# Moving the operand steps of the next head within a unit of masked attention

## The diff under test

Four constants move. The copy of the next unit's thresholds stands behind tile 6 and not 13; VectorE's step 1 behind tile 10 and not 11; ScalarE's middle copy behind the compare of tile 15, its last of the unit, and not behind that of 13; VectorE's step 2 behind tile 15 and not 14. Step 0 and the high copy stay where they were. The number and the shapes of the instructions are the same.

```diff
-THR_AT, HIGH_AT, MIDDLE_AT, BUILD_AT = 13, 10, 13, (4, 11, 14)
+THR_AT, HIGH_AT, MIDDLE_AT, BUILD_AT = 6, 10, 15, (4, 10, 15)
```

## The computation

```python
def attention(x, adj, W, a1, a2, H):          # both layers, cut to what matters
    seq = (x @ W).reshape(N, H, D // H)
    e = leaky_relu((seq @ a1)[:, :, None] + (seq @ a2)[:, None, :], 0.2)
    att = softmax(where(adj > 0, e, -inf))    # per head, N x N
    return att @ seq
x = layernorm(x + elu(attention(x, adj, ..., H=16) @ W_out + b_out))
x = layernorm(x + mlp(elu(attention(x, adj, ..., H=8))))
```

## The kernel as it stood

| what | value |
|---|---|
| median of 3 runs | 1112.08 us (1111.46 to 1112.79) |
| the profiled execution's own time | 1112.85 us |
| its span | 1111.0 us |
| TensorE (PE) busy | 1055.1 us (95%) |
| VectorE (DVE) busy | 922.7 us (83%) |
| ScalarE (ACT) busy | 824.5 us (74%) |
| mean granted TensorE clock | 0.994 |
| DMA | 70.63 MB, mean 64 GB/s |

### Profiler output for the unedited kernel

The page is one execution under the profiler, slowest core; times in us unless marked ns, Lnnn a source line. Parts: engine busy times, 40 slices in busy tenths (PEclk is TensorE's granted clock), DMA queues, the critical chain, the costliest instruction groups (busy, mean ns, idle before and its releaser), DMA issues.

```text
span 1111.0 us, 32613 instructions
## 1 busy us (share of the span) xinstructions
PE 1055.1 (95%) x13096; PEld 907.5 (82%) x13096; DVE 922.7 (83%) x1834; ACT 824.5 (74%) x691; POOL 1.6 (0%) x8
## 2 busy tenths in 40 slices
PE   5979999999999999999999998999999999999996
PEld 2439999999999999999654448999998999999442
DVE  3867999999999999999788137998997899978676
ACT  1159999999999999998154349878886888894551
POOL 0000000000000000000000000000000000000000
PEclk9989999999999999999999999999999999999999
DMA  8871111100011111110411012001000010000412
GB/s 339 338 302 40 40 40 40 40 30 29 29 37 37 40 40 40 40 41 2 134 58 76 38 41 77 21 21 40 21 21 22 26 35 21 20 21 30 123 68 84
DMA packets 21127, 70.63 MB, mean 64 GB/s; under 512 B 2848, under 2 KB 3744, under 8 KB 16384
## 3 DMA queue, kind: packets, MB, share of 16 engines
q1 hardware_dynamic: 20992, 68.66, 17.0%
HBM read 60.07 MB, written 8.59 MB: 62 GB/s over the span
## 4 chain that ended last, share of the span: by engine, by line
PE 69%; DVE 17%; issue 7%; ACT 4%; DMA 2%; DVEq 1%; SPq 0%; ACTq 0%; POOL 0%
PE psum L1049 41%; PE psum L1041 6%; PE psum L1012 6%; DVE arena L738 5%; PE psum L1118 4%; DVE num L760 4%; PE psum L1045 3%; ACT steps L451 3%; PE psum L1182 2%; PE psum L1159 2%; DVE step_v L710 2%; PE psum L1083 2%; DVE arena L750 1%; DMA arena<-adjT 1%; DMA feat<-xT 1%
## 5 line engine op out<-in xcount | busy, mean ns | idle before, releaser
L451 ACT ACTIVATE steps<-arena,thr_unit 128x1024 uint8<-128x1024 f32 (+1 forms) x464 | 668.4, 1517 | 11.0 <-DVE arena L738 9.4
L1049 PE MATMUL psum<-arena 128*128 128x100 bf16 (+1 forms) x9216 | 634.1, 225 | 23.4 <-DVE arena L738 12.1
L1049 PEld LDWEIGHTS psum<-arena 128*128 128x128 fp8e4 x9216 | 597.1, 97 | 29.3 <-issue 28.9
L738 DVE SCALAR_TENSOR_TENSOR arena<-steps,near 128x256 uint32<-128x256 uint32 (+1 forms) x464 | 247.7, 539 | 35.9 <-ACT steps L451 31.6
L1041 PE MATMUL psum<-arena 128*128 128x200 bf16 x1536 | 235.9, 249 | 7.2 <-DVE arena L702 7.2
L1045 PE MATMUL psum<-arena,near 128*128 128x100 bf16 x1536 | 223.5, 208 | 0.0
L750 DVE TENSOR_SCALAR arena<-arena 128x256 uint32<-128x256 uint32 (+1 forms) x416 | 142.4, 342 | 31.7 <-DVE arena L738 21.8
L1041 PEld LDWEIGHTS psum<-arena 128*128 128x128 fp8e4 x1536 | 150.0, 98 | 8.1 <-issue 8.0
L1045 PEld LDWEIGHTS psum<-arena,near 128*128 128x128 fp8e4 x1536 | 149.5, 97 | 0.0
L760 DVE TENSOR_REDUCE num<-psum 128x132 f32<-128x396 f32 (+1 forms) x256 | 126.7, 560 | 7.2 <-PE psum L1049 4.7
L1012 PE MATMUL psum<-w_proj,feat 128*128 128x512 f32 x256 | 114.8, 603 | 12.0 <-DMA feat<-xT 11.4
(11 more groups left out here) (76 smaller groups left out, 516.1 us busy)
## 6 DMA issues: line engine op xcount, KB each, us to landing
arena<-adjT SPq DMA_DIRECT2D x16, 1024.0 KB, 10.8
arena<-rows SPq DMA_DIRECT2D x16, 1024.0 KB, 5.0
arena<-rows SPq DMA_DIRECT2D x16, 512.0 KB, 3.8
feat<-xT SPq DMA_DIRECT2D x4, 1024.0 KB, 12.0
arena<-x SPq DMA_DIRECT2D x16, 256.0 KB, 2.7
x_keep<-arena SPq DMA_DIRECT2D x16, 256.0 KB, 2.0
arena<-x_keep SPq DMA_DIRECT2D x16, 256.0 KB, 2.7
out<-arena SPq DMA_DIRECT2D x16, 256.0 KB, 2.1
```

The costliest lines, as they stand in the source:

```text
L451: nc.scalar.activation(steps[:, lay.step_slot[use], 0:lay.W], row(lay, s % 2), ACT.Identity, bias=thr_unit[:, s % 2, 0, t:t + 1], scale=BIG)\
L738: nc.vector.scalar_tensor_tensor(out=masks(lay, slot, 0).bitcast(u32), in0=src.bitcast(u32), scalar=SIGNS, in1=near(lay, s, t).bitcast(u32 ...
L1049: last = nc.tensor.matmul(bank_out(lay, it, m, m + 1), masks(lay, t % MASK_SLOTS, m)[:, at], src[:, m, :], start=(first and m == 0), stop= ...
```

## On the chip

Run time went down by 0.74%.

The changed kernel takes 1104.59 us (median of 6 runs, 1103.36 to 1105.66); the kernel before took 1113.39 us (6 runs, 1111.46 to 1114.11) beside it. The ratio is 0.9926 with a 95% interval of 0.9916 to 0.9937: 8 to 9 us faster, a little over half of the 15 us that were forecast, and 0.6 us outside the range of 1093 to 1104 us. Part of that 0.6 us is the kernel before, which took 1.3 us more beside the changed kernel than the 1112.08 us from which the forecast was subtracted.

The account below looks back on a forecast made before the run. L0's period was taken as set by ScalarE's middle copy, then by VectorE at about 27.5 us. Saving 1.0 us a unit over some 15 units gave 1112 - 15 = 1097 us, range 1093 to 1104 us.

Parts of the forecast that it names:

- the ring: L0: ScalarE's 26.8 us of work plus 1.7 us of wait for VectorE's step 1 make the 28.5 us period.
- costs nothing new: Threshold copy at tile 6: no added cost, and ScalarE runs into the next unit without asking VectorE; no gain priced.
- the change removes no work: L0 unit: the engines' work stays; ScalarE's 1.92 us compare of tile 15 fills its 1.7 us wait.
- VectorE's floor: L0: VectorE then sets the period, 28.45 us less 0.97 us of waits, about 27.5; gain 1.0 us a unit.
- TensorE's wait for the last mask: L0, last block of a unit: step 2 no longer stands ahead of mask 15, for which TensorE waits 0.87 us.
- the wait before the middle copy should go: L0, ScalarE: its 1.7 us wait a unit for step 1 should go, leaving a floor of 26.8 us.
- Layer 1: TensorE is busy 366.8 of 370 us, hiding ScalarE's wait; at most a fraction of the 3 idle us expected.

## Review

### Why the prediction was right in direction and wrong in size

**The main cause of the outcome.** In the kernel before, layer 0 (L0) ran in a ring of waits: ScalarE's middle copy waited for VectorE's step 1, and VectorE's masks of tiles 1 and 2 of the next unit waited for ScalarE's compares, which stood behind that copy. The change opened the ring, which was worth 1.08 us a unit, and put 0.48 us a unit back into VectorE, which had become the engine that sets the period. The unit went from 28.48 to 27.88 us. With VectorE's steps 1 and 2 put back behind tiles 11 and 14, and the other two moves kept, the unit took 27.40 us and the kernel 1099.18 us (ratio to before 0.9869, interval 0.9853 to 0.9886), against 1104.59 us (0.9926, interval 0.9916 to 0.9937) with all four moves. So the later middle copy and the earlier threshold copy together gain about 14.6 us, and the moves of steps 1 and 2 give 5 to 6 us of it back.

**Right: ScalarE's middle copy closed the ring.** The forecast said that ScalarE's 26.8 us of work and 1.7 us of wait for step 1 were the 28.5 us period, and that a compare would fit in the wait. In the changed kernel VectorE never waits for a compare in steady L0 units; 13.6 us of such waits are gone. The later middle copy leads out of the ring only together with the early threshold copy: with that copy back behind tile 13, ScalarE waited 2.0 us a unit for it, the unit took 28.71 us and the kernel 1115.72 us, slower than before (ratio 1.0016, interval 1.0006 to 1.0026). The forecast said of the early copy that it costs nothing new and lets ScalarE into the next unit without asking VectorE, and put no price on that; without it nothing of the gain is left. Whether the early copy alone would gain anything was not tested.

**Wrong: "the change removes no work" was taken to mean that it adds no time, and VectorE's floor was put at 27.5 us.** This is the step that failed. The forecast took VectorE's new period as its old one, 28.45 us, less the 0.97 us for which it was idle. That keeps the old order of VectorE's instructions, and the change alters the order. The second mask of a tile reads the first; alone behind it, it starts 0.84 us after it, while an independent instruction starts after 0.60. Steps 1 and 2 had stood between the two masks of tiles 11 and 14 and had hidden that. Their new places, tile 10, whose gap was already filled, and tile 15, which has no second mask, hide nothing. Step 1 back at tile 11 alone gave 27.65 us a unit and 1101.58 us; both back gave 27.40. A further 0.09 us a unit is what the threshold copy costs at tile 6 (in the timeline 0.60 us from mask to copy, 0.09 from the copy to the next mask), while at tile 13 it was free in such a gap (0.84 us from mask to second mask with it and without it). The 0.48 us is shown by runs; the 0.09 was only read in the timelines, since putting that copy back brings the ring back.

The 0.97 us was itself too small, and this hid part of the miss. From the start of mask 0 to that of mask 2 it was 2.91 us before and 1.79 us after, so VectorE's waits had cost 1.12 us a unit: an instruction that has to wait also loses its overlap with the one before. So the old order's floor was 28.45 - 1.12 = 27.33 us, and 27.33 + 0.48 + 0.09 = 27.90 us agrees with the measured 27.88. The miss of 0.4 us a unit is 0.57 us left out, less 0.15 us underrated; that the two partly cancel, and that the forecast ended only 0.6 us outside its range, is luck. The forecast's 1.0 us over some 15 units made 15 us; the measured 0.60 us over some 14 makes 8.4.

A count of VectorE's waits for its own first mask is a poor measure of this. In the same stretch of L0 there were 29 before and 61 after. Tiles 1 and 2 have nothing between the masks in either kernel. About half of the additional waits are those of tile 13, whose gap is as long with the threshold copy in it: with both steps put back there were still 45. The gap of tile 11, on the other hand, isn't in the count: with step 1 alone put back there were 59. The starts show the loss; the count does not. Taking two more fillers away (normalisation steps from tiles 7 and 8 to 6 and 9, same instructions) took the unit to 28.21 us and the kernel to 1109.4 us.

The page "VectorE: DVE Perf Modes" of the Trainium skill, section "The DRAIN you can't avoid", says that the next VectorE instruction doesn't start until the pipeline is empty, but that one which is not held starts earlier. This trace agrees with the latter: an instruction that waits for nothing starts 0.60 us behind the start of a 0.68 us mask. The same section of the Trainium skill says, from eight copies in a row, that a semaphore after each costs nothing extra. This trace differs: behind an instruction of 0.68 or 0.69 us, one that has to wait for it starts after 0.73 us in one place and, for the second mask, after 0.84 us, and the runs show the difference in the kernel's time. The measurement decides.

**Wrong, without harm: TensorE's wait for the last mask.** The forecast counted it as a benefit that step 2 no longer stands ahead of mask 15, for which TensorE waited 0.87 us a unit. With both steps put back TensorE waited 0.35 us a unit for it, where with step 1 alone put back it hardly waited, and the unit was 0.25 us shorter. TensorE, 27.2 us busy, was never the engine that set the period; its wait seems to have cost only about 1 us once, at the end of the layer, where VectorE waits for TensorE's last unit (3.3 instead of 2.2 us).

**Wrong: that the wait before the middle copy should go.** ScalarE still stands 1.15 us there in each unit, and 26.7 + 1.15 is again about the period, the same sum from which the ring was concluded before. The sum proves nothing: an engine that waits in one place only always waits there for the period less its work. With step 1 placed later the unit got shorter, and the wait with it (0.95 us). What tells the two cases apart is VectorE's row: before, VectorE waited for ScalarE in each unit; after, it doesn't, so the ring is open and ScalarE's wait is slack.

**Layer 1.** The forecast had at most a fraction of its 3 idle us from there. From the last drain of L0 to that of L1 it was 1023.39 - 530.73 = 492.7 us before and 1014.37 - 523.17 = 491.2 us after, in one trace each. The traces show the 1.5 us as idle time of TensorE: it was 2.1 us of 346 before (673 to 1019 us) and 0.6 us of 345 after (665 to 1010 us). Which of the moves took it away was not tested.

### What to carry to other kernels

When two or three engines are within 1 us of each other, an engine's floor is its instructions from start to start, with the gaps of its own dependent pairs, and that depends on their order: before moving one, see what pair it stands between. Take a period from "busy plus wait" only where the waits form a closed ring; an engine that waits while nobody waits for it has slack. When a move is several moves, time them apart: here two of four gained nearly 15 us and the others gave 5 to 6 back. And take what a wait costs from the starts of the instructions around it, not from the idle time alone: here 0.97 us of idle time had cost 1.12.

### What the runs showed of the hardware that was not expected

Two VectorE instructions of which neither waits for the other overlap: behind a 128x512 uint32 mask of 0.68 us the next starts after 0.60 us. The second mask, which waits on the first one's semaphore and has the increment of another semaphore between that wait and itself, starts after 0.84 us. Where an instruction has the wait alone, behind a 128x512 f32 add of 0.69 us, it starts after 0.73 us; what makes the rest of the 0.84 was not tested. An instruction of 0.17 to 0.25 us between the two masks is free, one of 1.25 us hides the 0.24 us in full. From the end of a VectorE copy to the start of the ScalarE instruction that waited for it there were 0.20 us, in the one place read.
